# Residual loads on ScalarE's queue and a deadline order for the key stage's mixings, in a fused two-layer kernel on eight cores

## The diff under test

The residual loads move from SyncE's program to ScalarE's: block 0 is issued behind the eviction of the last r unit, blocks 1 and 2 in the o stage behind the squares of slice 7 of the block before. The order of the 96 mixings becomes: 16 of block 0 for ck, then for each ck unit (b, s) the cr mixing of its own slice and the ck mixing of slice s of the next block, ahead of the ck eviction on ScalarE. The normalising passes of block 1 move into the o stage's third block, those of block 2 into the ck stage's first block, and the eight ternary halves from ck blocks 0 and 1 into ck blocks 1 and 2.

```diff
--- before.py
+++ after.py
@@ -241,15 +241,9 @@
     s_out = [sem(f"s_out{g}") for g in range(4)]
 
     def mix_step(b, s):
-        if s < 4 and b:
-            return [(b, 1, 8 + 2 * s), (b, 1, 9 + 2 * s)]
-        if 4 <= s < 12 and b < 2:
-            return [(b + 1, 0, 2 * s - 8), (b + 1, 0, 2 * s - 7)]
-        if s >= 12 and b < 2:
-            return [(b + 1, 1, 2 * s - 24), (b + 1, 1, 2 * s - 23)]
-        return []
-
-    MIX = [(0, j, k) for j in range(2) for k in range(16)]
+        return [(b, 1, s)] + ([(b + 1, 0, s)] if b < 2 else [])
+
+    MIX = [(0, 0, k) for k in range(16)]
     MIX += [key for b in range(3) for s in range(SL) for key in mix_step(b, s)]
     MIXI = {key: i for i, key in enumerate(MIX)}
 
@@ -363,11 +357,6 @@
                 tern_load(t + 4)
         tern_load(FF1)
         tern_load(FF1 + 1)
-        for b in range(3):
-            e.wait_ge(s_mm, U[("o", 8, b - 1) if b else ("r", 15, 2)] + 1)
-            for g in range(4):
-                e.dma_start(out=X[:, b, 4 * g + 1:4 * g + 5, :],
-                            in_=xB[b, :, 4 * g:4 * g + 4, :]).then_inc(s_xo[b][g], 16)
         for t in range(FF1, 32):
             tern_store(t)
             if t + 2 < 32:
@@ -640,6 +629,12 @@
                 e.activation(Xh[:, b, s + 1, W + lo:2 * W], tmp[:, i % 2, lo:W],
                              AF.Square).then_inc(s_ea, 1)
 
+        def x_load(b):
+            e.wait_ge(s_mm, U[("v", 15, 2) if b else ("r", 15, 2)] + 1)
+            for g in range(4):
+                e.dma_start(out=X[:, b, 4 * g + 1:4 * g + 5, :],
+                            in_=xB[b, :, 4 * g:4 * g + 4, :]).then_inc(s_xo[b][g], 16)
+
         def x4_load(b, g):
             e.dma_start(out=x4(b, 4 * g, 4), in_=xB[b, :, 4 * g:4 * g + 4, :]).then_inc(s_x4[b][g], 16)
 
@@ -721,6 +716,8 @@
         for s in range(HEAD, SL):
             for w, t, b in [(w, s, b) for w in "rk" for b in range(3)]:
                 evict(w, t, b)
+                if (w, t, b) == ("r", SL - 1, 2):
+                    x_load(0)
                 if h < 32:
                     absum(h)
                     h += 1
@@ -737,23 +734,21 @@
                     g = s // 4
                     e.dma_start(out=x1s[b, :, 4 * g:4 * g + 4, :],
                                 in_=X[:, b, 4 * g + 1:4 * g + 5, :]).then_inc(s_x1s[b][g], 16)
+                if b < 2 and s == 7:
+                    x_load(b + 1)
                 if b and s == 4:
                     math(2 + b)
                 if b == 1 and s >= 9:
                     scaled2(0, 0, s - 9)
                 if b == 2 and s < 9:
                     scaled2(0, 0, 7 + s)
-                if b == 2 and s >= 9:
-                    scaled2(0, 1, s - 9)
-        for k in range(7, 16):
-            scaled2(0, 1, k)
         for b in range(3):
             for s in range(SL):
-                evict("ck", s, b)
+                for key in mix_step(b, s):
+                    scaled2(*key)
                 if b == 0 and s == 3:
                     math(5)
-                for key in mix_step(b, s):
-                    scaled2(*key)
+                evict("ck", s, b)
                 if b == 2 and s == 11:
                     for bb in range(3):
                         x4_load(bb, 0)
@@ -1049,29 +1044,24 @@
                     math(2 + b)
                 if b == 1 and s in (5, 7, 9, 11):
                     z2(0, s // 2 - 2)
+                if b == 2 and s in (5, 8, 11, 14):
+                    z2(1, s // 3 - 1)
                 if b == 1 and s >= 9:
                     lerp2(0, 0, s - 9)
                 if b == 2 and s < 9:
                     lerp2(0, 0, 7 + s)
-                if b == 2 and s >= 9:
-                    lerp2(0, 1, s - 9)
             fold2(b, 7)
             fold_end(3 + b)
-        for k in range(7, 16):
-            lerp2(0, 1, k)
-        for b in range(2):
-            for g in range(4):
-                z2(1 + b, g)
-            if b == 0:
-                math(5)
-            for s in range(4, SL):
+        for b in range(3):
+            for s in range(SL):
                 for key in mix_step(b, s):
                     lerp2(*key)
-                if s < 12 and s % 2:
-                    tern(FF1 + 4 * b + (s - 5) // 2)
-            for s in range(4):
-                for key in mix_step(b + 1, s):
-                    lerp2(*key)
+                if b == 0 and s == 3:
+                    math(5)
+                if b == 0 and s in (5, 8, 11, 14):
+                    z2(2, s // 3 - 1)
+                if b and s % 4 == 2:
+                    tern(FF1 + 4 * (b - 1) + s // 4)
         for s in range(SL - TAIL):
             for b in range(3):
                 evict_cv(s, b)
```

## The program it belongs to

```python
h = layernorm(x);   hp = shift(h)                 # shift: one row down
xr, xk, xv = mu_r*h + (1-mu_r)*hp, mu_k*h + (1-mu_k)*hp, mu_v*h + (1-mu_v)*hp
r = sigmoid(xr @ Wr.T);  ek = exp(u + xk @ Wk.T);  v = xv @ Wv.T
wkv = ek * v / (ek + 1e-08)
x1 = x + (r * wkv) @ Wout.T
h2 = layernorm(x1); h2p = shift(h2)
r2 = sigmoid(mix(h2, h2p, cmu_r) @ cWr.T)
k2 = square(relu(mix(h2, h2p, cmu_k) @ cWk.T))
x2 = x1 + r2 * (k2 @ cWv.T)
x3 = layernorm(x + x2)
w_t = clip(round(w / mean(|w|)), -1, 1)           # ternary weight
out = layernorm(x3 + x3 @ (w_t * mean(|w|)).T + bias)
```

## Where the time went without the edit

| | |
|---|---|
| time, median of 3 runs | 1106.43 us (1103.84 to 1107.04) |
| span of the profiled execution, slowest core (4) | 1102.4 us |
| spans of the 8 cores | 1091.0 to 1102.4 us |
| TensorE matmul busy | 998.9 us (91%), 6342 recorded |
| VectorE busy | 622.4 us (56%) |
| ScalarE busy | 427.9 us (39%) |
| GpSimd busy | 85.3 us (8%) |
| chain that ended last | TensorE 70%, VectorE 11%, issue 8%, ScalarE 6%, DMA 3% |

### Profiler output for the unedited kernel

One profiled execution on the slowest core, in us unless ns is written; L12 is line 12 of the kernel. 1 busy time (PEld: TensorE's weight loads), 2 busy tenths in 40 slices (PEclk: granted clock), 3 DMA queues, 4 the chain that ended last, 5 costly groups with the idle time before them and its releaser, 6 DMA issues.

```text
span 1102.4 us, 19316 instructions; the slowest of 8 cores (1091.0 to 1102.4 us)
## 1 busy us (share of the span) xinstructions
PE 998.9 (91%) x6342; PEld 652.6 (59%) x6342; DVE 622.4 (56%) x951; ACT 427.9 (39%) x785; POOL 85.3 (8%) x170
## 2 busy tenths in 40 slices
PE   5979999999999999559999989999999996699990
PEld 3646566666666666336666556666666664366660
DVE  4976893111115545234989877022444467777887
ACT  4876772334331111012244869411111113465331
POOL 2100001001000002000023000000000000000000
PEclk9978888889999999869999999999999998799995
DMA  9830509999988898993499406696767531200213
GB/s 223 158 104 15 87 17 142 242 225 213 224 197 177 189 216 193 178 267 147 157 205 194 123 9 138 158 204 130 178 126 182 116 78 57 77 1 1 103 78 128
DMA packets 49489, 155.88 MB, mean 141 GB/s; under 512 B 5488, under 2 KB 15856, under 8 KB 49392
## 3 DMA queue, kind: packets, MB, share of 16 engines
q0 software_dynamic: 18144, 66.07, 35.1%
q1 hardware_dynamic: 27792, 71.68, 22.1%
q10 hardware_dynamic: 3456, 16.91, 4.4%
HBM read 195.40 MB, written 21.10 MB: 196 GB/s over the span
## 4 chain that ended last, share of the span: by engine, by line
PE 70%; DVE 11%; issue 8%; ACT 6%; DMA 3%; DVEq 1%; ACTq 0%; SPq 0%; POOL 0%; POOLq 0%
PE ps L538 67%; DMA X<-xB 2%; ACT aT L606 2%; DVE M L842 1%; DVE X L823 1%; DVE S L882 1%; DVE x4b L823 1%; DVE S L885 1%; DMA wts<-w_t 1%; DVE x4a L823 1%; PE ps L482 1%; PE ps L477 1%; ACT Xh L682 1%; PE ps L468 1%; ACT aT L629 1%
## 5 line engine op out<-in xcount | busy, mean ns | idle before, releaser
L538 PE MATMUL ps<-M,wsl 128*128 128x342 bf16 (+1 forms) x2304 | 361.7, 323 | 10.3 <-POOL M L436 9.5
L538 PEld LDWEIGHTS ps<-M,wsl 128*128 128x128 bf16 x2304 | 234.6, 102 | 137.4 <-issue 12.4
L538 PE MATMUL ps<-mb,wsl 128*128 128x342 bf16 (+2 forms) x1536 | 229.5, 312 | 32.5 <-DVE X L902 25.5
L538 PE MATMUL ps<-Xh,wsl 128*128 128x342 bf16 (+1 forms) x1536 | 224.5, 309 | 0.0
L538 PEld LDWEIGHTS ps<-mb,wsl 128*128 128x128 bf16 x1536 | 150.4, 98 | 111.6 <-issue 34.7
L538 PEld LDWEIGHTS ps<-Xh,wsl 128*128 128x128 bf16 x1536 | 150.0, 98 | 74.8 <-issue 0.8
L632 ACT ACTIVATE r_t<-ps 128x342 f32<-128x342 f32 (+2 forms) x96 | 43.5, 453 | 245.7 <-PE ps L538 241.4
L538 PE MATMUL ps<-Xh,w 128*128 128x342 bf16 (+1 forms) x768 | 114.5, 310 | 8.9 <-ACT Xh L682 8.7
L853 DVE TENSOR_TENSOR tmp<-ps,s_t 128x342 f32<-128x342 f32 (+1 forms) x48 | 24.5, 511 | 155.3 <-PE ps L538 119.5
L538 PEld LDWEIGHTS ps<-Xh,w 128*128 128x128 fp8e4 x768 | 75.5, 98 | 47.7 <-issue 11.4
L958 DVE TENSOR_TENSOR tmp<-ps,r_t 128x342 f32<-128x342 f32 (+1 forms) x48 | 24.6, 512 | 117.8 <-PE ps L538 117.8
(11 more groups left out here) (106 smaller groups left out, 826.5 us busy)
## 6 DMA issues: line engine op xcount, KB each, us to landing
ffst<-wt_ffn SPq DMA_DIRECT2D x64, 512.0 KB, 9.9
wsl<-wt_r POOLq DMA_DIRECT2D x18, 512.0 KB, 10.1
wsl<-wt_k POOLq DMA_DIRECT2D x18, 512.0 KB, 9.8
wsl<-wt_v POOLq DMA_DIRECT2D x18, 512.0 KB, 9.5
X<-xB SPq DMA_DIRECT2D x12, 688.0 KB, 12.2
x1s<-X ACTq DMA_DIRECT2D x12, 688.0 KB, 9.2
xp<-x1s SPq DMA_DIRECT2D x48, 172.0 KB, 4.7
wsl<-wt_o POOLq DMA_DIRECT2D x16, 512.0 KB, 17.9
```

The lines of the kernel that those rows point to most:

```text
L538: mm = e.matmul(bank(key)[:, lo:W], lhs[:, k, :], rhs, start=(k == 0), stop=(k == CH - 1))
```

## Timing with the edit

New time over old: 1.0061, so slower.

The changed kernel takes 1111.99 us (median of 13 runs) where the kernel before takes 1107.04 us: ratio 1.0061, 95% interval 1.0035 to 1.0086. It is slower by 0.6%, about 7 us. Ratio and interval leave out the slow runs, in which one die lags at a lower clock, so that the ratio is not the quotient of the two medians.

A forecast was written before the change was run, and what follows sets the result against it. TensorE was taken to bound the kernel wherever it is fed, but not around the change, where it idles 25.5 us for the late residual. Terms of 18 us (residual) and 6 us (key stage) sum to 24 us: 1082 us, range 1071 to 1095.

The forecast's parts named there:

- Spread by deadline, VectorE and ScalarE keep up with 2.33 us per unit: Key stage: with mixings and passes spread by deadline, both engines match TensorE's unit pace; 6 us booked of 10 us.
- the old holes: Key stage, 600 to 680 us: TensorE idle 2.7, 2.2 and 1.8 us, with low clock some 3 us more.
- The risk that VectorE gets eight passes more into an output stage it already fills: Output stage: VectorE gets eight more passes of 1.58 us each; named as a reservation before booking 6 us.
- The step that books 18 us for the residual wait of 25 us: Output stage start: issuing the residual load earlier on ScalarE removes VectorE's 24.84 us wait; 18 us booked, not all 28.
- The step that has the wait take a low clock with it (0.50 and then 0.87): Output stage start: the low clock goes away together with the residual wait, worth about 2 us more.
- The strongest way to the other side: Early residual starves weights and ternary tiles, second block's passes delay VectorE's evictions: 1112 us; chance of slower 0.05.

## Review

### Why the prediction was wrong

The forecast was 1082 us (1071 to 1095), 24 us faster; the kernel became 0.6% slower. Both of its terms failed: 18 us for the residual loads, which gained 2.9, and 6 us for the new order of the key stage, which lost 10.

**The main cause of the loss: key mixings with a deadline and no slack.** The changed kernel makes one key mixing of the next block in each of the 16 steps of a key block, so the last is due just before TensorE starts that block. The kernel before made two a step in steps 4 to 11 and had them four steps early in program order. With the new order alone, the residual loads left on SyncE's queue, the kernel took 1.0091 of the time before (1.0060 to 1.0122), and its key stage 130.5 us against 122.7. With the changed kernel's key mixings spread over steps 0 to 11, and nothing else altered, the time fell back from 1.0061 to 0.9993 (0.9977 to 1.0010), and the key stage from 129.9 to 123.1 us; TensorE's waits for those mixings fell from 9.8 to 0.2 us on core 2, from which all figures of a single core below are.

**The step "Spread by deadline, VectorE and ScalarE keep up with 2.33 us per unit", booked at 6 us.** It holds for busy times only: a step has 2.1 us of ScalarE's instructions (0.43, 0.49 and two scalings in 1.22) and, with two mixings of 0.57 and two passes of 1.58 in every third step, 2.2 us of VectorE's. That is as if the engines ran side by side. They run in turns. A step's eviction on ScalarE writes over X and waits for the step's mixing on VectorE, and that mixing stands behind the two passes of 1.58 us each of block 2. A step with passes takes ScalarE 4.0 us, and three steps 8.2 us where TensorE takes 7.0. Cutting these eight passes to 16 columns brought the key stage from 129.9 to 120.8 us and the waits from 9.8 to 2.8 us, with the order left alone. The forecast saw that the old holes would go, and they did: 6.3 us of waits for ck evictions are gone. It didn't ask what a late ScalarE would hit next. A late eviction has six PSUM banks in front of it before TensorE notices; a late operand has none.

**The risk that VectorE gets eight passes more into an output stage it already fills.** The output stage's blocks 1 and 2 took 78.7 us before and after. The cost came behind it: TensorE waits 3.3 us in the key stage for the folded sums of block 2, a wait that the kernel before doesn't have. That these passes cause it was not tested by itself.

**The step that books 18 us for the residual wait of 25 us.** The wait did go, but with the loads moved alone the kernel gained 0.26% (0.9974, 0.9962 to 0.9986), 2.9 us. That the DMA engines were full was read rightly, and then 18 of the 28 us of wait and low clock were booked all the same. Full engines meant that most of the hole was waiting for bytes in some order: from 425 to 500 us core 2 moved 16.00 MB at 213 GB/s before and 16.17 MB at 216 GB/s after. With the 2.8 MB of block 0's residual asked for at 417.1 us in place of 445.5, a weight slice landed after 33.1 us in place of 22.7 and a ternary store after 13.1 in place of 8.9. TensorE waited 7.46 us for an eviction of v behind such a store and 10.2 us for weights, in place of 25.0 us for the residual. With the loads moved, the old order kept and block 0's residual not loaded at all, 6 to 7 us more were gained (0.9909 against 0.9974), and the stretch from the last v unit to the last o unit of block 0 took 55.9 us against 63.3. The Trainium skill, "DMA: Bandwidth & Descriptors", section "Issuing engines are not separate DMA queues", has it that DMAs begun on the scalar, sync or gpsimd engine all end up on the same 16 DMA engines and interleave there; by that rule the other queue gives only an earlier place, and the trace agrees (213 and 216 GB/s).

**The step that has the wait take a low clock with it (0.50 and then 0.87), worth about 2 us more.** It went the other way. One long wait became five shorter ones, and the clock stayed low between them, while TensorE worked: 0.74, 0.82 and 0.84 in the stretches from 440 to 500 us, where core 2 of the kernel before had 0.68 and 0.64 while it mostly waited and then 1.00. The same 320 matmuls took 55.2 us in place of 49.5. So of the 7.3 us by which the waits fell there (25.0 to 17.7), 5.7 went into slower matmuls; in the medians of the eight cores it was 4.1 of 7.8. In the new hole of the key stage the clock fell to 0.74.

**The strongest way to the other side, as told,** was 1112 us through starved weights and late evictions. The changed kernel's median is 1111.99 us. That the time fits is luck, as the mechanism is another one: the starving only ate the gain of the loads, the output stage's evictions cost nothing there, and the loss came from the mixings.

**Left open:** how much of ScalarE's lag comes from the statistics of block 2 and from the lag left by the output stage. With thin passes 2.8 us of waits for mixings remain. Open too is why the order alone lost 2 us of its 10 in a stretch ahead of the key stage in which no program differs.

### What to carry to other kernels

Before a wait for a load is booked as gain, add up the bytes that must land before the last consumer of that stretch: if the DMA engines are full to its end, an earlier place for one load is a later place for another. Where the long wait comes back as short ones, look at the granted clock between them as well as at their sum. When work is put in the order of its deadlines, sort the deadlines by what a miss costs: an eviction has the free banks as slack, an operand of the next block has none and wants to be some steps early. Two engines that wait for each other within a step are added, not compared: sum the step along its chain, the passes that stand in its way included, before calling it under TensorE's pace.

### What the runs showed of the hardware that was not expected

- In a stretch broken by waits of 1.5 to 7.5 us the granted clock was 0.74, 0.82 and 0.84 (440 to 500 us, changed kernel, core 2), against 1.00 from 380 to 440 and from 500 to 520 us. A hole cut into pieces saved TensorE less than its waits tell: in the medians of the cores they fell from 25.6 to 17.8 us, and the stretch from the last v unit to the last o unit of block 0 only from 65.2 to 63.3 us.
- A clock of 0.81 held for 160 us on cores 4 to 7 of the kernel before, in the r/k/v stage, with TensorE busy for 159.2 of them, and for 120 us on cores 4 and 5 alone of the changed kernel, in the o and key stages, with TensorE busy throughout. On core 4 of the changed kernel it hid the hole of the key stage: the 16 units of key block 1 took it 43.3 us, against 49.1 in the median of the cores, and its waits for key mixings were 4.1 us against 9.8 on core 2. Comparing the slowest cores alone would have shown a clock and not the cause.
